# Sums over the whole window: 128 one-hot columns for each product in the tensor pass of a graph network

## What was changed

The one-hots get room for all 128 columns of a window and are zeroed once at the start of the pass. TensorE streams all 128 columns for each sum and writes 128 columns of PSUM. VectorE's compare writes the columns up to the largest reach so far, which is the group's own reach for all but the last group, and its adds read the group's reach as before. The first compare waits for the zeroing, which VectorE makes ahead of its loop.

```diff
+REACHED = list(itertools.accumulate(REACHES, max))
...
-        hot = s.sb("hot", [P, 2, GROUP_TILES, MOST_REACH])
+        hot = s.sb("hot", [P, 2, GROUP_TILES, WIN])
...
-                            ins = nc.tensor.matmul(sums[:, r, a * WIN:a * WIN + REACHES[q]], prod[:, r, t, :], hot[:, r, t, 0:REACHES[q]],
+                            ins = nc.tensor.matmul(sums[:, r, a * WIN:(a + 1) * WIN], prod[:, r, t, :], hot[:, r, t, :],
                                                    start=(t == 0), stop=(t == GROUP_TILES - 1))
...
-                shape = [P, GROUP_TILES, REACHES[q]]
-                nc.vector.tensor_tensor(hot[:, r, :, 0:REACHES[q]], iota[:, 0:REACHES[q]].unsqueeze(1).broadcast_to(shape),
+
+                shape = [P, GROUP_TILES, REACHED[q]]
+                if q == 0:
+                    dve.wait_ge(emptied, 1)
+                nc.vector.tensor_tensor(hot[:, r, :, 0:REACHED[q]], iota[:, 0:REACHED[q]].unsqueeze(1).broadcast_to(shape),
...
+            nc.vector.memset(hot[:], 0.0).then_inc(emptied, 1)
```

More of the change, by code:

```diff
@@ L1110, in tensor_pass @@
             extra["room"].rearrange("p (r t f) -> p r t f", r=2, t=GROUP_TILES)
-        ea0_made, step, dotted = s.sem("ea0_made"), s.sem("step"), s.sem("dotted")
+        ea0_made, step, dotted, emptied = s.sem("ea0_made"), s.sem("step"), s.sem("dotted"), s.sem("hot_emptied")
         hidden_ps, weight_ps = s.ps("hidden", [P, 512]), s.ps("weight", [P, 2, 512])
```

## The program it belongs to

```python
y0, y1 = _fctp(x0, x1, node_attr, W_l10, W_l11)
h = jax.nn.silu(edge_length_embedded @ W_fc1 * (1.0 / math.sqrt(N_BASIS)))
w = h @ W_fc2 * (1.0 / math.sqrt(N_HID))
w1, w2, w3, w4 = (w[:, 0 * MUL:1 * MUL], w[:, 1 * MUL:2 * MUL], w[:, 2 * MUL:3 * MUL], w[:, 3 * MUL:4 * MUL])
x0s = y0[edge_src]
x1s = y1[edge_src]
mid0a = w1 * x0s * ea0
mid0b = w4 * jnp.einsum('eum,em->eu', x1s, ea1) * (1.0 / math.sqrt(3.0))
mid1a = (w2 * x0s)[:, :, None] * ea1[:, None, :]
mid1b = w3[:, :, None] * x1s * ea0[:, None, :]
edge_features = jnp.concatenate([mid0a, mid0b, mid1a.reshape(E, -1), mid1b.reshape(E, -1)], axis=1)
agg = jax.ops.segment_sum(edge_features, edge_dst, num_segments=N)
```

## The kernel as it stood

| | before |
|---|---|
| median of 3 runs | 4540.03 us (4525.09 to 4560.76) |
| the profiled execution | 4523.99 us, span 4522.1 us |
| mean granted clock of TensorE over the span | 0.795 of 2.4 GHz |
| the sums of the tensor pass (line 1232) | 3136 records, 128.3 to 1432.6 us |
| mean busy shares, 100 to 1500 us | PE 85.45%, DVE 63.21%, ACT 36.26%, GpSimd 57.76% |

### Profiler output for the unedited kernel

One profiled execution on the slowest core, in us unless ns is written; L12 is line 12 of the kernel. 1 busy time (PEld: TensorE's weight loads), 2 busy tenths in 40 slices (PEclk: granted clock), 3 DMA queues, 4 the chain that ended last, 5 costly groups with the idle time before them and its releaser, 6 DMA issues. The chain is left out here.

```text
span 4522.1 us, 67128 instructions
## 1 busy us (share of the span) xinstructions
PE 3440.9 (76%) x22048; PEld 2373.1 (52%) x22049; DVE 2339.9 (52%) x7488; ACT 1270.1 (28%) x2767; POOL 2824.7 (62%) x2851
## 2 busy tenths in 40 slices
PE   2899898888888788875553454987788868896886
PEld 1788676766666555553332223555455545554444
DVE  5566666667655566656665674225323352324223
ACT  1323333344342444434433232002111031112112
POOL 2656666566553466744774765773777757775775
PEclk8556777678767888986555557999999989998998
DMA  5212626557684344421444457883888748885876
GB/s 179 72 53 59 97 59 97 83 92 101 93 94 110 96 119 112 119 70 36 79 78 92 88 92 186 262 246 106 264 264 260 249 170 264 262 263 183 259 240 185
DMA packets 470576, 659.32 MB, mean 146 GB/s; under 512 B 108665, under 2 KB 335266, under 8 KB 469462
## 3 DMA queue, kind: packets, MB, share of 16 engines
q1 hardware_dynamic: 356438, 377.29, 33.5%
q0 software_dynamic: 113792, 277.69, 23.3%
HBM read 542.27 MB, written 112.46 MB: 145 GB/s over the span
## 5 line engine op out<-in xcount | busy, mean ns | idle before, releaser
L1704 POOL DMA_INDIRECT pass_rows<-table_sage,src_idx x1136 | 1088.2, 958 | 366.5 <-issue 338.5
L1153 POOL DMA_INDIRECT pass_rows<-table_tensor,src_idx x784 | 790.9, 1009 | 511.0 <-PE pass_sums_ps L1232 309.3
L1763 PE MATMUL pass_dense_ps<-x 128*128 128x512 f16 x2352 | 549.3, 386 | 28.4 <-DMA x<-table_sage 27.5
L2641 POOL DMA_INDIRECT sort_rows<-table_sort,slot_idx x392 | 397.0, 1013 | 184.4 <-issue 118.9
L1375 POOL DMA_INDIRECT pass_rows<-table_gate,src_idx x338 | 330.8, 979 | 180.4 <-issue 94.5
L1763 PE MATMUL pass_dense_ps<-rb 128*128 128x512 f16 x2058 | 423.8, 360 | 25.6 <-DMA rb<-table_sage 24.3
L2555 PE MATMUL pass_counts_ps<-rc 128*128 128x512 bf16 (+13 forms) x1064 | 314.9, 428 | 115.7 <-ACT re L2588 80.6
L1763 PEld LDWEIGHTS pass_dense_ps<-x 128*128 128x128 bf16 x2352 | 221.6, 99 | 278.3 <-DMA x<-table_sage 29.2
L1825 DVE TENSOR_TENSOR pass_scaled_sums<-pass_sums_ps,rc 128x54 f32<-128x54 f32 (+18 forms) x340 | 61.0, 221 | 577.0 <-PE pass_sums_ps L1788 557.6
L1788 PE MATMUL pass_sums_ps<-pass_hot,pass_rows 128*128 128x68 bf16 (+18 forms) x5472 | 214.4, 193 | 159.3 <-DMA pass_rows<-table_sage,src_idx 148.1
L1211 PE MATMUL pass_weight_ps<-fc,pass_hidden 100*128 100x128 f32 x1576 | 319.0, 367 | 15.5 <-ACT pass_hidden L1170 14.9
(11 more groups left out here) (377 smaller groups left out, 5984.1 us busy)
## 6 DMA issues: line engine op xcount, KB each, us to landing
rb<-dense SPq DMA_DIRECT2D x98, 512.0 KB
x<-dense SPq DMA_DIRECT2D x196, 256.0 KB
x<-table_sage SPq DMA_DIRECT2D x196, 192.0 KB
dense<-re SPq DMA_DIRECT2D x11, 3136.0 KB, 27.0
rb<-dense SPq DMA_DIRECT2D x98, 296.0 KB
pass_counts<-dense SPq DMA_DIRECT2D x98, 256.0 KB
rb<-table_sage SPq DMA_DIRECT2D x196, 96.0 KB
table_sage<-x SPq DMA_DIRECT2D x24, 768.0 KB
```

The lines of the kernel that those rows point to most:

```text
L1153: nc.gpsimd.indirect_dma_start(rows[:, h, t, :], None, table, bass.IndirectOffsetOnAxis(ap=idx[:, at:at + 1], axis=0)).then_inc(gathered[h ...
L1704: nc.gpsimd.indirect_dma_start(rows[:, h, t, :], None, table, bass.IndirectOffsetOnAxis(ap=idx[:, at:at + 1], axis=0)).then_inc(gathered[h ...
L1763: ins = nc.tensor.matmul(dense_ps[:, a * most_cols + at:a * most_cols + to], table_ring[:, k, from_table:from_table + P], counts_ring[:, k ...
L2641: nc.gpsimd.indirect_dma_start(rows[:, b, j, :], None, table, bass.IndirectOffsetOnAxis(ap=slot_idx[:, at:at + 1], axis=0)).then_inc(gathe ...
```

## Forecast, written ahead of the run

TensorE at low clock was taken to bound the pass, then GpSimd: 5.1 us plus a guessed 0.8 is 5.9 us a group, 196 groups 1156 us against 1305, about 150 us less, so 4390 us (4300 to 4490).

## Measured

Faster: a run takes 3.7% less time than it did.

| | before | after |
|---|---|---|
| median of 4 runs each, same comparison | 4536.77 us (4525.09 to 4560.76) | 4373.20 us (4369.31 to 4377.27) |
| ratio to before | | 0.9633, 95% interval 0.9592 to 0.9674 |
| the profiled execution | 4523.99 us, span 4522.1 us | 4369.31 us, span 4367.4 us |
| mean granted clock over the span | 0.795 | 0.859 |
| first to last sum of the tensor pass | 128.3 to 1432.6 us | 128.7 to 1284.1 us |

The kernel is 3.7% faster, by 164 us at the medians. In the two profiles the pass is 149 us shorter (1304.3 to 1155.4 us). What lies behind it takes 3089 us before (1433 to 4522 us) and 3082 us after (1285 to 4367 us), at a mean clock of 0.84 in both.

A forecast was written before the change was run, and what follows sets the result against it.

The forecast's parts named there:

- The clock would rise with the columns: Tensor pass: streaming 128 columns per sum was expected to hold TensorE at the 2.4 GHz level for most of it.
- Added columns are nearly free at full clock: TensorE's sums at full clock: eight weight loads take 0.97 us ahead of 128-column products as ahead of the sums.
- At half clock they would cost 0.38 us a group: TensorE's sums at half clock: eight 128-column records take 2.05 us, eight 10-column ones 1.86; at most 74 us over 196 groups.
- GpSimd would set the pace, 5.1 us a group at the best: Tensor pass: with TensorE faster, GpSimd, which gathers the rows, sets the pace; its 309.3 us wait for sums is the most saved.
- 993 us: Tensor pass: GpSimd's own 790.9 us plus 201.7 us of idle time other than for the sums, assumed to stay.
- 0.8 us a group for waits on VectorE, on ScalarE and on the table's build: Tensor pass: a guessed allowance on top of GpSimd's 5.1 us, making 5.9 us a group.
- The total: Whole kernel: 4390 us, about 150 us less, from a pass of 1156 us against 1305.

## Looking back

### Why the prediction was right, and where a step of it was not

**The main cause.** The kernel is 3.7% faster because the added columns keep TensorE's clock at 2.4 GHz in the tensor pass: the mean granted clock there rose from 0.70 to 0.92. With the sums alone made narrow again and everything else of the change kept, the clock was 0.71 and the ratio to before 0.9985 (0.9948 to 1.0023). With wide sums in the first 20 groups alone the clock was 1.00 from 200 us up to the last of them and down to 0.50 within 20 us behind it.

**The clock would rise with the columns: right.** It was argued from a stretch in which PE had no gap and stayed at half clock with sums of 10 columns. Sums of 4 to 82 columns gave a clock of 0.70 over the pass, at least 64 columns gave 0.79 and a ratio of 0.982, 128 gave 0.92 and 0.9633. With the sums left narrow and a bf16 matmul beside them made four times instead of once, the clock rose to 0.81 too. The Trainium skill, "TensorE: Matmul & The Clock Gate", in "What's actually happening", says that a hardware block sets the clock by how busy TensorE has been recently. If busy is read as the share of time with a matmul record, this trace does not agree: PE was busy in 10.00 of 10 us at a clock of 0.50 (330 to 340 us before).

**Added columns are nearly free at full clock: right.** A record took 0.122 us of PE with 128 columns and 0.117 us before with 28 to 30, at a clock of 1.00 in both (500 to 530 us).

**At half clock they would cost 0.38 us a group: somewhat too much, and hardly paid.** The 0.38 us came from the lengths of eight records of 10 and of 128 columns, 1.86 and 2.05 us, but such lengths overlap. From the first sum of a group to the product behind them were 3.27 us with 10 columns and 3.54 us with 128, 0.27 us more, and the clock was up again within 6 us of the end of the wait that had brought it down.

**GpSimd would set the pace, 5.1 us a group at the best: right in stretches, not over the pass.** Between 500 and 600 us there were 20 groups in 100 us. Over the pass its gathers and its idle time other than for the sums did not stay at 993 us as assumed, but took 1029.5 us, 5.25 us a group, and it still waited 122.2 us for the sums (309.3 before).

**0.8 us a group for waits on VectorE, on ScalarE and on the table's build: the size met by luck, the causes partly wrong.** The pass took 1155 us, 5.9 us a group, as forecast. The 159 us above 993 us are the 37 us by which GpSimd's own and other idle time grew and the 122.2 us that it waited for the sums. About half of that wait has a cause that the forecast did not name: gathered rows that land late. Nine waits of GpSimd, 58 us together, each end 6 to 9 us after VectorE got rows that it had waited over 5 us for, and the longest two of VectorE (15.4 and 11.9 us) are among those. All eight of VectorE's waits for rows of more than 6 us ended 15 to 27 us behind the issue of a store of the table of counts (3136 KB, 15 stores in the pass); as from 400 to 410 us, when PE had no record, the DMA share was 1.07 to 1.20 and a store had been issued at 391 us. That the stores hold the rows up fits, but no run took a store away or moved it, so that cause is not shown. Two more long waits of GpSimd, 8.4 and 10.4 us, do lie behind ScalarE's work for the build, which had itself waited for such a store. The totals of ScalarE's and VectorE's waits for rows (263.2 and 154.4 us, 53.7 and 58.1 before) say less: engines that keep up with the gathers wait for rows in any case. The term was a guess, and only its size came out.

**The total.** Forecast 4390 us, measured 4373 us. The pass gave what was forecast (150 and 149 us); the other 15 us of the medians' 164 us are within the spread of the kernel before (4525 to 4561 us), the profiles showing 7 us of them behind the pass.

### What to carry to other kernels

Read the granted clock beside the busy share: here TensorE was busy in 10.00 of 10 us at a clock of 0.50 and was not at its limit, as added columns took the mean clock of the pass from 0.70 to 0.92. Where a float32 matmul is so narrow that its columns hardly count in its time, widening it with zero columns is cheap (about 5 ns a record here, at full clock from some 29 to 128 columns) and can return the full clock to every matmul of the stage; added columns that have a time of their own can cost just what they give back, as the hidden layer's matmul made four times did (ratio 1.0034). The gain ends where the next engine sets the pace, so read that engine's wait for TensorE first: here GpSimd's 309 us of waiting for the sums bounded the gain, and half of it came.

### What the runs showed of the hardware that was not expected

- Columns that are all zero hold the clock: at 220 us the groups reach 12 columns, so that 116 of 128 streamed columns are zero, and the clock was 0.97 over 200 to 300 us. With the same one-hots and only the reach streamed it was 0.55.
- Spare work can be free: 158 us more of one product in the pass, the hidden layer's matmul made four times, left the time unchanged (ratio 1.0034, 0.9990 to 1.0077), since the clock rose from 0.70 to 0.81.
- The time of the kernel before goes with its clock: of 19 runs on one chip the fastest took 4457 us at a mean clock of 0.810 and the slowest 4559 us at 0.786. The four runs of the changed kernel took 4369 to 4377 us at 0.859 to 0.861. What makes the clock differ from run to run is not shown.
